# Cross attention scores of four head pairs in one block, copied out of PSUM by two engines

## The edit

All four pairs of a group are issued in one block, and all four projections follow. ScalarE copies the even head of a pair and VectorE the odd one; a score bank is free once both copies are done. The maxima are taken from the copies in SBUF, after VectorE's four copies of the group; the first group has none of its own, and the second compares with it.

```diff
 def scores(b, g, p):                     # TensorE
     if n >= 2:
-        pe.wait_ge(max_done, 2 * (n - 1))
+        pe.wait_ge(s_copied, n - 1)
+        pe.wait_ge(s_taken, n - 1)
...
 def keys_and_scores(b, g, also=None):    # TensorE; values_and_scores and ScalarE's two alike
-    for q in (0, 2):
-        for p in (q, q + 1):
-            scores(b, g - 1, p)
-        for p in (q, q + 1):
-            project_k(b, g, p)
-            if also:
-                also(p)
+    for p in range(PAIRS):
+        scores(b, g - 1, p)
+    for p in range(PAIRS):
+        project_k(b, g, p)
+        if also:
+            also(p)
...
+def await_room(eng, b, g, p):
+    if b and g == 0:
+        eng.wait_ge(pv_done, (b - 1) * PAIRS + p + 1)
+        eng.wait_ge(sum_done, (b - 1) * XH + 2 * (p + 1))
+    if b == p == 0:
+        if g == 1:
+            eng.wait_ge(qp_done, 2 * PAIRS)
+        if g == 2:
+            eng.wait_ge(q_stored, 16 * 2)
+        if g == 3:
+            eng.wait_ge(xT_done, B)
...
 def copy_score(b, g, p):                 # ScalarE
     act.wait_ge(s_done, n + 1)
...
-    for e in range(2):
-        nc.scalar.activation(s[:, 2 * p + e, 4 * g:4 * g + 4, :], ps_e[:, 2 * (n % 2) + e], ACT.Copy) \
-            .then_inc(s_copied, 1)
+    await_room(act, b, g, p)
+    nc.scalar.activation(s[:, 2 * p, 4 * g:4 * g + 4, :], ps_e[:, 2 * (n % 2)], ACT.Copy).then_inc(s_copied, 1)
...
+def take_scores(b, g):                   # VectorE
+    for p in range(PAIRS):
+        n = nth_s(b, g, p)
+        dve.wait_ge(s_done, n + 1)
+        await_room(dve, b, g, p)
+        nc.vector.tensor_copy(s[:, 2 * p + 1, 4 * g:4 * g + 4, :], ps_e[:, 2 * (n % 2) + 1]).then_inc(s_taken, 1)
...
 def max_scores(b, g, p):                 # VectorE
     for e in range(2):
-        dve.wait_ge(s_copied, 2 * n + e + 1)
-        bank = ps_e[:, 2 * (n % 2) + e]
-        if g:
-            dve.wait_ge(max_done, 2 * (n - PAIRS) + e + 1)
-            ins = nc.vector.tensor_tensor(top[:, p, e], bank, top[:, p, e], ALU.max)
-        else:
-            ins = nc.vector.tensor_copy(top[:, p, e], bank)
-        ins.then_inc(max_done, 1)
+        dve.wait_ge(s_taken if e else s_copied, n + 1)
+        if g == 1:
+            so_far = s[:, 2 * p + e, 0:4, :]
+        else:
+            dve.wait_ge(max_done, maxima(b, g - 1, p) + e + 1)
+            so_far = top[:, p, e]
+        nc.vector.tensor_tensor(top[:, p, e], s[:, 2 * p + e, 4 * g:4 * g + 4, :], so_far, ALU.max) \
+            .then_inc(max_done, 1)
+
+def group_scores(b, g, also=None):
+    take_scores(b, g)
+    for p in range(PAIRS):
+        if g:
+            max_scores(b, g, p)
+        if also:
+            also(p)
```

More of the change, by code:

```diff
@@ L166, in cross_attention @@
         s_copied = sem("s_copied")
+        s_taken = sem("s_taken")
         max_done = sem("max_done")
@@ L215, in nth_s, with maxima @@
             return (b * NQ + g) * PAIRS + p
+        def maxima(b, g, p):
+            return 2 * ((b * (NQ - 1) + g - 1) * PAIRS + p)
+        def await_room(eng, b, g, p):
[9 more added lines that the diff above has]
+                    eng.wait_ge(xT_done, B)
         block = ctx.enter_context(nc.Block())
@@ L445, in turn_max @@
                 if p:
-                    pe.wait_ge(max_done, 2 * (nth_s(b, NQ - 1, PAIRS - 1) + 1))
+                    pe.wait_ge(s_copied, nth_s(b, NQ - 1, PAIRS - 1) + 1)
+                    pe.wait_ge(s_taken, nth_s(b, NQ - 1, PAIRS - 1) + 1)
                 for e in range(2):
@@ L517, in keys_and_scores @@
             def keys_and_scores(b, g, also=None):
-                for q in (0, 2):
-                    for p in (q, q + 1):
-                        scores(b, g - 1, p)
-                    for p in (q, q + 1):
-                        project_k(b, g, p)
-                        if also:
-                            also(p)
-            def values_and_scores(b, g, also=None):
[L527 to L533, removed]
+                for p in range(PAIRS):
[4 more added lines that the diff above has]
+                        also(p)
+            def values_and_scores(b, g, also=None):
+                for p in range(PAIRS):
+                    scores(b, g, p)
+                for t in range(4):
+                    project_v(b, g, t)
+                    if also:
+                        also(t)
             def last_group(b):
@@ L671, in keys_and_scores @@
             def keys_and_scores(b, g, also=None):
[L672 to L678, removed]
-            def values_and_scores(b, g):
[L681 to L685, removed]
+                for p in range(PAIRS):
+                    copy_score(b, g - 1, p)
+                for p in range(PAIRS):
+                    copy_key(b, g, p)
+                    if also:
+                        also(p)
+            def values_and_scores(b, g):
+                for p in range(PAIRS):
+                    copy_score(b, g, p)
+                for t in range(4):
+                    copy_v(b, g, t)
             def round_ctx(b, ks):
@@ L791, in copy_xT @@
                     .then_inc(xT_copied, 1)
+            def take_scores(b, g):
+                for p in range(PAIRS):
+                    n = nth_s(b, g, p)
+                    dve.wait_ge(s_done, n + 1)
+                    await_room(dve, b, g, p)
+                    nc.vector.tensor_copy(s[:, 2 * p + 1, 4 * g:4 * g + 4, :], ps_e[:, 2 * (n % 2) + 1]).then_inc(s_taken, 1)
             def max_scores(b, g, p):
@@ L796, in max_scores @@
                 for e in range(2):
-                    dve.wait_ge(s_copied, 2 * n + e + 1)
-                    bank = ps_e[:, 2 * (n % 2) + e]
-                    if g:
-                        dve.wait_ge(max_done, 2 * (n - PAIRS) + e + 1)
-                        ins = nc.vector.tensor_tensor(top[:, p, e], bank, top[:, p, e], ALU.max)
-                    else:
-                        ins = nc.vector.tensor_copy(top[:, p, e], bank)
-                    ins.then_inc(max_done, 1)
+                    dve.wait_ge(s_taken if e else s_copied, n + 1)
[8 more added lines that the diff above has]
+                take_scores(b, g)
+                for p in range(PAIRS):
+                    if g:
+                        max_scores(b, g, p)
+                    if also:
+                        also(p)
             def max_pair(b, p):
                 n = b * PAIRS + p
-                dve.wait_ge(max_done, 2 * (nth_s(b, NQ - 1, p) + 1))
+                dve.wait_ge(max_done, maxima(b, NQ - 1, p) + 2)
                 nc.vector.tensor_tensor(top[:, p, :, 0:2], top[:, p, :, 0:2], top[:, p, :, 2:4], ALU.max).then_inc(half_max, 1)
@@ L843, in last_group, with of_pair @@
             def last_group(b):
[L844 to L847, removed]
+                def of_pair(p):
+                    max_pair(b, p)
+                    if p == 1:
                         diagonal(b, 0)
+                group_scores(b, NQ - 1, of_pair)
             statistics(0)
@@ L858, in _ @@
                 copy_xT(2 * p + 1)
[L859 to L864, removed]
+            for g in range(NQ - 1):
+                group_scores(0, g)
             last_group(0)
@@ L874, in _ @@
                     shift(b - 1, h)
[L875 to L882, removed]
+                group_scores(b, 0)
+                group_scores(b, 1, lambda p: output(b - 1) if p == 2 else None)
+                group_scores(b, 2)
                 last_group(b)
```

## The computation

```python
q = (x @ Wq).reshape(B, N, NUM_HEADS, HEAD_DIM).transpose(0, 2, 1, 3)
k = (context @ Wk).reshape(B, M, NUM_HEADS, HEAD_DIM).transpose(0, 2, 1, 3)
v = (context @ Wv).reshape(B, M, NUM_HEADS, HEAD_DIM).transpose(0, 2, 1, 3)
attn = jax.nn.softmax(jnp.einsum('bhnd,bhmd->bhnm', q, k) * scale, axis=-1)
out = jnp.einsum('bhnm,bhmd->bhnd', attn, v)
```

## Where the time went without the edit

| what | before |
|---|---|
| median of 3 runs | 1540.59 us (1538.96 to 1541.45) |
| span of the profiled execution | 1539.8 us |
| TensorE matmul busy | 1504.3 us (98%) |
| VectorE busy | 722.1 us (47%) |
| ScalarE busy | 709.9 us (46%) |
| GpSimd busy | 705.5 us (46%) |
| granted TensorE clock | 9 tenths or more in all 40 slices |
| score copies by ScalarE, L662 | 256, 602 ns each |
| maxima by VectorE from the bank, L801 | 192, 683 ns each |
| first group's copies by VectorE from the bank, L803 | 64, 684 ns each |

### Its profile

How to read it: one execution, slowest core, us unless ns; L and a number is a source line. 1 busy time by engine, 2 the same in 40 slices (tenths; PEclk the granted TensorE clock), 3 DMA queues, 4 the chain that set the end, 5 groups by cost and what they waited for, 6 DMA issues and landing times. The chain is left out here.

```text
span 1539.8 us, 25515 instructions
## 1 busy us (share of the span) xinstructions
PE 1504.3 (98%) x9986; PEld 1214.8 (79%) x9987; DVE 722.1 (47%) x1104; ACT 709.9 (46%) x1197; POOL 705.5 (46%) x559
## 2 busy tenths in 40 slices
PE   8999999999999999999999999989999999999997
PEld 6678888888888888888888888865577777888886
DVE  5124533532731822732543453393365565567552
ACT  3344544544544643554454454343566454454531
POOL 3112931951752572481492293076421116688651
PEclk9999999999999999999999999999999999999999
DMA  6111041032114104103104103115100085567522
GB/s 218 62 56 50 14 131 35 29 90 70 35 49 111 35 29 121 45 26 107 63 1 131 47 17 107 45 50 198 42 29 28 29 285 173 145 195 200 151 38 37
DMA packets 57606, 127.85 MB, mean 83 GB/s; under 512 B 7136, under 2 KB 11296, under 8 KB 57504
## 3 DMA queue, kind: packets, MB, share of 16 engines
q1 hardware_dynamic: 48832, 109.81, 22.4%
q0 software_dynamic: 4304, 8.44, 2.8%
q10 hardware_dynamic: 4368, 8.18, 1.8%
HBM read 94.22 MB, written 33.24 MB: 83 GB/s over the span
## 5 line engine op out<-in xcount | busy, mean ns | idle before, releaser
L307 POOL TENSOR_TENSOR ctx_l<-stage,ctx_h 128x1024 fp32r<-128x1024 f32 x62 | 147.5, 2400 | 481.1 <-ACT ctx_h L693 481.1
L374 PE MATMUL pair_ps<-ctx_h,wk 128*128 128x512 f32 x1024 | 331.1, 394 | 0.0
L374 PE MATMUL pair_ps<-wv,ctx_h 128*128 128x512 f32 x992 | 312.1, 396 | 1.0 <-POOL ctx_l L307 1.0
L801 DVE TENSOR_TENSOR s_top<-ps_s,s_top 128x512 f32<-128x512 f32 x192 | 121.2, 683 | 339.2 <-ACT s L662 339.2
L374 PEld LDWEIGHTS pair_ps<-ctx_h,wk 128*128 128x128 f32 x1024 | 192.3, 188 | 42.5 <-issue 1.2
L374 PEld LDWEIGHTS pair_ps<-wv,ctx_h 128*128 128x128 f32 x992 | 181.3, 188 | 43.0 <-POOL ctx_l L307 1.5
L374 PE MATMUL pair_ps<-ctx_l,wk 128*128 128x512 f32 x512 | 199.5, 390 | 0.0
L644 ACT ACTIVATE vt<-pair_ps 128x512 f32<-128x512 f32 x126 | 75.2, 598 | 267.3 <-PE pair_ps L374 206.1
L374 PE MATMUL pair_ps<-wv,ctx_l 128*128 128x512 f32 x496 | 193.6, 390 | 0.0
L662 ACT ACTIVATE s<-ps_s 128x512 f32<-128x512 f32 x256 | 132.9, 602 | 60.6 <-PE ps_s L438 36.7
L637 ACT ACTIVATE kT<-pair_ps 128x512 f32<-128x512 f32 x128 | 76.6, 598 | 177.1 <-PE pair_ps L374 177.1
(11 more groups left out here) (309 smaller groups left out, 2355.1 us busy)
## 6 DMA issues: line engine op xcount, KB each, us to landing
stage<-in_ctx_dram SPq DMA_DIRECT2D x63, 512.0 KB, 4.1
rows_scratch<-bo SPq DMA_DIRECT2D x66, 258.5 KB, 5.1
raw_u<-in_up_dram SPq DMA_DIRECT2D x32, 512.0 KB, 4.0
stage<-in_down_dram SPq DMA_DIRECT2D x16, 512.0 KB, 4.1
raw_e<-in_down_dram SPq DMA_DIRECT2D x16, 512.0 KB, 4.1
bo<-rows_scratch ACTq DMA_DIRECT2D x22, 258.5 KB, 3.2
s<-in_x_dram SPq DMA_DIRECT2D x2, 1024.0 KB, 10.3
q_scratch<-s SPq DMA_DIRECT2D x2, 1024.0 KB, 4.6
```

What stands on the lines that cost most here:

```text
L307: nc.gpsimd.tensor_tensor(lo, raw, hi, ALU.subtract).then_inc(done, 1)
L374: mm = nc.tensor.matmul(out, w(c), m(c), start=(c + k == 0), stop=(c == DC - 1 and k == 2))
L801: ins = nc.vector.tensor_tensor(top[:, p, e], bank, top[:, p, e], ALU.max)
```

## Timing with the edit

The kernel now needs 3.1% more time.

The changed kernel takes 1589.26 us (1584.45 to 1589.98, 4 runs) against 1539.95 us measured beside it: ratio 1.0313, 95% interval [1.0301, 1.0325], so it is slower by some 49 us. The profiled execution went from a span of 1539.8 to 1588.2 us.

A forecast was written before the change was run, and what follows sets the result against it. TensorE, busy 98% of the span, was taken to bound the kernel. Terms 33 + 2 + 2 - 6 = 31 us gave 1571 us, 8 times in 10 between 1559 and 1581; slower by over 0.2% had 0.91.

The forecast's parts named there:

- Where it is lost: First group of each batch but the first: third score pair waits 1.2 us, third projection stands still 3.8 us.
- The step that failed: Behind the third projection's wait: four projections end near 936.1, against 931.45; 4.7 us lost, 7 times, 33 us.
- The gain of fewer blocks: One score block per group in place of two: a switch costs about 0.3 us, 23 plain blocks return 6 us.
- Waits of the first batch and the end: Two first-batch blocks behind a rounding add 2 us; in the last group four VectorE copies delay final shifts 2 us.
- The rivals: From follow-up runs, no chances given: division costs, 1550 us or more; other engines slow the matmuls, no gain, 1589 us.

## Afterwards

### Why the prediction was wrong in its size

The main cause: with all four score pairs ahead of the projections, TensorE needs a projection bank back before GpSimd has finished the sums that ScalarE's last score copy waits for. The key copy that frees the bank stands behind that score copy, so TensorE stood still for about 3.3 us in each of seven batches (23.0 us), and behind each of these waits its granted clock fell to half, which made the matmuls there 14.3 us longer in all. Another 9.5 us are seven waits of 1.35 us for a score copy that stands behind a rounding of context. With two key copies moved ahead of the late score copies, and nothing else changed, the kernel took 1548.6 us in place of 1589.3; with that rounding moved behind the score copies as well, 1539.8 us.

- **Where it is lost** was foreseen: the first group of each batch but the first, through the bank behind the key copy. The forecast waits were 1.2 and 3.8 us; the trace has 1.35 and 3.27 to 3.34. Seven times both make 9.5 + 23.0 = 32.5 us. The forecast made 7 x 5.0 = 35 us of the same waits, and 33 after a saved switch of blocks in each. ScalarE's in-order queue is what joins unrelated work here. The key copy ran at 970.46, right behind the score copy of 969.96, though the 12 matmuls of its projection, which began at 962.09, were done near 965. The Trainium skill, under "TensorE: Matmul & The Clock Gate", section Architectural detail, calls the queues of ScalarE and VectorE strict FIFO. The trace agrees, as these two copies show.
- **The step that failed** is the end of the four projections behind the wait, "Four projections end near 936.1, against 931.45: 4.7 us lost", counted seven times. It let TensorE go on at the usual 0.39 us a matmul after the wait; a slower clock stood in no term of the sum. The matmuls lasted 0.63 us for some 3 to 6 us, at a granted clock of 0.50 (1.2 GHz), where the engine had just stood still for 3.3 us. Before, the second group's scores of batch 7 came 15.31 us after the first group's; with 4.7 us lost they should have come after 20.0 us, and they came after 22.93 us. With 14 matmuls for nothing in each of the waits the clock there stayed at 1.00 and the kernel took 1575.4 us. So the clock is the one large term that the forecast lacked. That 1575.4 lies near the predicted 1571 is not proof of the rest of the sum, as the next term was wrong too. The Trainium skill, under "TensorE: Matmul & The Clock Gate", section What's actually happening, puts it so: "the default state is throttled, and activity releases the throttle." The trace agrees, with 0.50 behind the wait and 1.00 in the run that filled it.
- **The gain of fewer blocks** was put at 6 us, from an idle time of 0.3 us a switch (16.5 us in 56). It was mis-sized: the 16.5 us were idle time of weight loads, which run beside the matmuls, and ahead of the score matmuls there was 0.0. A matmul starts 0.23 us behind the one before in any case. In the kernel before, TensorE's timeline around a score block reads:

```profile
923.25 0.39 PE L374 MATMUL pair_ps<-ctx_l,wk 128*128 128x512 f32 x1
923.48 0.39 PE L374 MATMUL pair_ps<-ctx_h,wk 128*128 128x512 f32 x1
923.79 2.06 PE L438 MATMUL ps_s<-qT,kT 64*128 64x128 f32 x32
925.78 0.50 PE L374 MATMUL pair_ps<-ctx_h,wk 128*128 128x512 f32 x1
926.12 0.39 PE L374 MATMUL pair_ps<-ctx_l,wk 128*128 128x512 f32 x1
```

Between the starts 923.48 and 923.79 only 0.08 us are more than a step, and between 925.78 and 926.12 0.11 us. A saved block is worth some 0.2 us at best, and a stretch without the new waits shows less, as the starts of the scores of the second group of batch 1 and of the first group of batch 2 do (lengths may be cut where the answer's window ends). Before:

```profile
199.05 2.06 PE L438 MATMUL ps_s<-qT,kT 64*128 64x128 f32 x32
...
305.81 2.06 PE L438 MATMUL ps_s<-qT,kT 64*128 64x128 f32 x32
```

and after:

```profile
206.52 1.72 PE L456 MATMUL ps_s<-qT,kT 64*128 64x128 f32 x26
...
313.11 1.16 PE L456 MATMUL ps_s<-qT,kT 64*128 64x128 f32 x15
```

That is 106.76 us before and 106.59 after, for six blocks of two pairs against three of four. With the new waits taken away, by two key copies and the rounding moved in ScalarE's queue, the merged order measured 1539.8 us against 1540.5 in blocks of two: no gain that can be told from none.
- **Waits of the first batch and the end** were forecast at 2 us each. The trace has 1.7 us of waits in the first batch. At the end of batch 7 TensorE waits 2.59 us for the spread of the maxima where it waited 1.28 us, and the clock fell there too (0.57 from 1052 to 1056), so that the eight matmuls behind it became longer. Before and after:

```profile
1003.60 3.59 PE L594 MATMUL pair_ps<-wxo,stage 128*128 128x512 f32 x8
...
1053.08 4.94 PE L611 MATMUL pair_ps<-wxo,stage 128*128 128x512 f32 x8
```

A wait of 1.22 us for an exponential behind them is gone in return, and the end, from the last transposes of maxima to TensorE's sums of the last exponentials, took 23.9 us in place of 22.6: near the forecast, but partly by luck, since the clock's share was not in it.
- **The rivals**: with the copies divided and the old order of issue kept, the kernel took 1540.5 us, so the division is not the cause; and 14 added matmuls in each wait could not have helped against contention with other engines. One thing stays open: each wait of 3.3 us begins 7.7 us after the end of a wait of 1.35 us, and no run shows what the longer one does to the clock alone.

### What to carry to other kernels

When work is issued earlier on the bounding engine, go through the in-order queues of the others: a copy that could be late for nothing now stands ahead of one that the bounding engine needs, and the remedy may be the order of that one queue. Price a new wait of TensorE with the clock behind it: here each 3.3 us of standing still cost some 2 us more, as the matmuls after it ran at half clock. Where such a wait can't be removed, matmuls for nothing in it are worth measuring; here 14 of them in each of seven waits gave back 11 to 14 us of 49.

### What the runs showed of the hardware

The same wait did not always cost the same. From the restart to the next score block 7.05 us passed in batch 1 (199.47 to 206.52) and 8.53 us in batch 7 (971.10 to 979.63), for the same 24 matmuls; before, they took 5.67 us in batch 7. In two of the seven batches (restarts at 327.54 and 713.37) the first matmuls behind the wait still ran at a clock of 1.00, and it fell to 0.50 a little over 1 us later.

The waits of 1.35 us left the clock at 1.00. At the end of the last batch TensorE waits for the spread of the maxima, and again 0.47 us shortly behind it. There the clock stayed at 1.00 behind 1.28 us in the kernel before. It fell behind 2.59 us in the changed kernel, and behind 2.15 us with only the copies divided (0.68 from 1004 to 1008). Yet with only the two key copies moved it stayed at 1.00 behind the same 2.59 us, and the eight matmuls took 3.60 us.

Taking the maxima from SBUF in place of PSUM made VectorE no faster. Groups of instructions after (count | busy us, mean ns | idle before):

```profile
L803 DVE COPY s<-ps_s 128x512 f32<-128x512 f32 x128 | 88.6, 692 | 516.9 <-PE ps_s L456 460.5 <-POOL wxo L359 56.4
L815 DVE TENSOR_TENSOR s_top<-s,s_top 128x512 f32<-128x512 f32 x128 | 80.3, 684 | 0.0
```

684 ns from SBUF, where the same maximum with the bank as an operand took 683 ns before; copying to SBUF first was work added on VectorE (722.1 to 772.0 us busy), and none of it came back in the maxima.
